# Mean of g from ScalarE's sums of the turned rows, y scaled when it is centred, and row tile 2 joining later

### What is the reference?

```python
h = jnp.maximum(_layernorm(x, axis=-1), 0.0)        # x: (8192, 256) f32, eps 1e-5
x = x + _L0_gnn_ref(h, adj, W_fc, b_fc, w_att, b_att)

def _L0_gnn_ref(X, A, W_fc, b_fc, w_att, b_att):
    H = X @ W_fc + b_fc
    d = H.shape[1]                                  # 256
    s_src = H @ w_att[:d]
    s_dst = H @ w_att[d:]
    scores = s_src[:, None] + s_dst[None, :] + b_att
    scores = jnp.where(A > 0, scores, jnp.float32(-1e9))   # A: (8192, 8192) int32
    alpha = jax.nn.softmax(scores, axis=1)
    return alpha @ H
```

### What does the change do?

GpSimd's sums of g go. ScalarE's move of the turned tiles out of PSUM now applies the relu and also sums each row of what it moves (`y_sums`); at the end VectorE reduces these and spreads them (`mean_row`), and two products with `w_ext` give the mean of g. Since that needs final y, rstd (and the negated mean times rstd) is computed before centring and applied there, by both engines; the stores of g are plain copies, two tiles at a time. One reciprocal and three operations replace the earlier Newton sequence, and `neg_mean` becomes its fifth step. TensorE turns all four tiles of a group before it multiplies them. The order of statistics and early mask steps is given by new tables, with 21 early steps where there were 17. The first row tiles' pieces take row tiles 0 and 1 alone up to tile 12; row tile 2 takes tiles 0 to 15 in the piece that ends at 16 (`JOIN`). In the part that is not shown, tiles are declared in the new shapes, the checks on the value range move ahead of `es`, and the wait for the mean moves into `epilogue`, ahead of the operation that uses it.

```diff
@@ -58,11 +58,11 @@
 RING = 4
 UNROLL = 8
 FIRST_ROWS = 3
-PAIRS_G = GT // 2
-STATS_AFTER = {0: (1,), 1: (2,), 2: (3,), 3: (4, 5), 4: (6,), 5: (7, 8), 6: (9,), 7: (10,), 9: (11,), 11: (12,), 12: (13,), 13: (14,), 14: (15,)}
-EARLY_STEPS = [0] * 7 + [2, 3, 2, 3, 1, 1, 1, 1, 3]
+JOIN = 16
+STATS_BEFORE = {1: (2,), 2: (3,), 3: (4,), 4: (5,), 5: (6, 7), 6: (8,), 7: (9, 10), 8: (11, 12), 10: (13,), 11: (14,), 12: (15,)}
+EARLY_STEPS = [0] * 9 + [3, 2, 2, 2, 4, 4, 4]
...
@@ -323,31 +323,9 @@
             for i in range(RAW_TILES):
                 load_tile(i, i)
-            pool.wait_ge(g_ready, GT)
-            nc.gpsimd.tensor_copy(g_part[:], g_ext[:, 0:GT, 0:D]).then_inc(part_sum, GT)
-            def add_group(g):
-                for n in range(GT):
-                    pool.wait_ge(g_ready, GT * g + n + 1)
-                    pool.wait_ge(part_sum, GT * (g - 1) + n + 1)
-                    nc.gpsimd.tensor_tensor(g_part[:, n], g_part[:, n], g_ext[:, GT * g + n, 0:D], ALU.add).then_inc(part_sum, 1)
-            with pool.Fori(1, 7) as g:
-                add_group(g)
-            pool.wait_ge(masked, F)
-            load_tile(RAW_TILES, 0)
-            with pool.Fori(7, 12) as g:
-                add_group(g)
-            pool.wait_ge(masked, 2 * F)
-            load_tile(RAW_TILES + 1, 1)
-            with pool.Fori(12, NG) as g:
-                add_group(g)
-            for n, other in ((0, 1), (2, 3)):
-                pool.wait_ge(part_sum, NT)
-                nc.gpsimd.tensor_tensor(g_part[:, n], g_part[:, n], g_part[:, other], ALU.add).then_inc(part_sum, 1)
-            pool.wait_ge(part_sum, NT + 2)
-            nc.gpsimd.tensor_tensor(g_sum, g_part[:, 0], g_part[:, 2], ALU.add).then_inc(g_sum_ready, 1)
+            for i in range(RAW_TILES, AHEAD):
+                pool.wait_ge(masked, F * (i - RAW_TILES + 1))
+                load_tile(i, i % RAW_TILES)
             def next_tile(i, slot):
@@ -365,40 +343,29 @@
             pe.wait_ge(ident_ready, 2)
-            def turn(w, m):
-                q = 2 * PAIRS_G * w + m
-                g, k = 2 * w + m // PAIRS_G, m // PAIRS_G % 2
-                if m % PAIRS_G == 0:
-                    pe.wait_ge(y_dve, DC * (g + 1))
-                else:
-                    pe.wait_ge(y_act, (GT - DC) * (g + 1))
-                wait(pe, yt_ready, q - 1)
-                for n in range(2):
+            def turn(g, k):
+                pe.wait_ge(y_dve, DC * (g + 1))
+                pe.wait_ge(y_act, (GT - DC) * (g + 1))
+                wait(pe, yt_ready, KH * g)
+                for h in range(KH):
+                    for n in range(GT):
+                        mm = nc.tensor.transpose(turn_acc[:, h, n * P:(n + 1) * P], y[:, k, n, h * P:(h + 1) * P], ident[:])
+                    mm.then_inc(yt_psum, 1)
+            def times_w(g, k):
+                pe.wait_ge(yt_ready, KH * (g + 1))
+                for n in range(GT):
+                    wait(pe, g_ready, GT * (g - 1) + n + 1 + (n + 1) % 2)
                     for h in range(KH):
-                        mm = nc.tensor.transpose(turn_acc[:, m % 2, n * D + h * P:n * D + (h + 1) * P],
-                                                 y[:, k, m % PAIRS_G * 2 + n, h * P:(h + 1) * P], ident[:])
-                mm.then_inc(yt_psum, 1)
-            def times_w(w, m):
-                q = 2 * PAIRS_G * w + m
-                pe.wait_ge(yt_ready, q + 1)
-                for n in range(2):
-                    t = 2 * q + n
-                    wait(pe, g_ready, t - GT + 1)
-                    for h in range(KH):
-                        mm = nc.tensor.matmul(g_acc[:, (2 * m + n) % GT, 0:NE], y_t[:, m % 2, n * D + h * P:n * D + (h + 1) * P], w_ext[:, h],
+                        mm = nc.tensor.matmul(g_acc[:, n, 0:NE], y_t[:, k, h, n * P:(n + 1) * P], w_ext[:, h],
                                               start=(h == 0), stop=(h == KH - 1))
                     mm.then_inc(g_psum, 1)
-            def two_groups(w, last=False):
-                for m in range(2 * PAIRS_G):
-                    if not (last and m == 2 * PAIRS_G - 1):
-                        turn(w, m + 1)
-                    times_w(w, m)
             turn(0, 0)
             pe.wait_ge(w_ready, 1)
-            two_groups(0)
+            for g in range(2):
+                turn(g + 1, (g + 1) % 2)
+                times_w(g, g)
             pe.wait_ge(w_sq_ready, 1)
             pe.wait_ge(consts, 2)
@@ -406,13 +373,22 @@
                 mm = nc.tensor.matmul(side_acc[:, 0, 0:D], ones_n[:], w_sq[:, k], start=(k == 0), stop=(k == KH - 1))
             mm.then_inc(norms_psum, 1)
             with pe.Fori(1, NG // 2 - 1) as w:
-                two_groups(w)
-            two_groups(NG // 2 - 1, last=True)
+                for k in range(2):
+                    turn(2 * w + k + 1, 1 - k)
+                    times_w(2 * w + k, k)
+            turn(NG - 1, 1)
+            times_w(NG - 2, 0)
+            times_w(NG - 1, 1)
             pe.wait_ge(extremes_ready, 3)
             nc.tensor.transpose(side_acc[0:3, 0, 0:P], extremes[:], ident[:]).then_inc(extremes_turned, 1)
             pe.wait_ge(max_step, 2)
             nc.tensor.matmul(extremes_all, ones_n[0:3, :], max_diag[:], start=True, stop=True).then_inc(extremes_all_ready, 1)
+            pe.wait_ge(mean_rows_ready, KH)
+            for h in range(KH):
+                mm = nc.tensor.matmul(side_acc[:, 1, 0:D], mean_rows[:, h], w_ext[:, h, 0:D], start=(h == 0), stop=(h == KH - 1))
+            mm.then_inc(g_mean_psum, 1)
             def products(bank, slot, t):
@@ -434,17 +410,17 @@
                 pe.wait_ge(es_ready, 3)
                 for first, end in PIECES:
                     pe.wait_ge(lo_dve, end)
-                    for row in range(FIRST_ROWS):
+                    for row in range(FIRST_ROWS if end >= JOIN else FIRST_ROWS - 1):
                         if first == 0:
                             pe.wait_ge(transposed, F * (row + 1))
-                        for t in range(first, end):
+                        begin = first
+                        if end == JOIN and row == FIRST_ROWS - 1:
+                            pe.wait_ge(transposed, F * FIRST_ROWS)
+                            begin = 0
+                        for t in range(begin, end):
                             mm = products(row, row, t)
                         if end == NT:
                             mm.then_inc(summed, 1)
-                    if end == NT - LAST_PIECE:
-                        pe.wait_ge(g_sum_ready, 1)
-                        nc.tensor.matmul(side_acc[:, 1, 0:D], ones_n[:], g_sum, start=True, stop=True).then_inc(g_mean_psum, 1)
                 def row_tile(i, bank, slot):
@@ -498,63 +474,62 @@
                 nc.scalar.activation(std[:, bass.ds(GT * g, GT)], mean_var[:, bass.ds(g, 1), :, 1], ACT.Sqrt, bias=eps[:, 0:1]).then_inc(std_ready, 1)
             def centre(g, k, n):
-                act.wait_ge(neg_mean_ready, g + 1)
-                wait(act, yt_psum, PAIRS_G * (g - 1))
+                act.wait_ge(rstd_step, RSTD_STEPS * (g + 1))
+                wait(act, yt_psum, KH * (g - 1))
                 nc.scalar.activation(y[:, k, n], g_ext[:, bass.ds(GT * g + n, 1), 0:D], ACT.Relu,
-                                     bias=neg_mean[:, bass.ds(g, 1), n - DC:n - DC + 1]).then_inc(y_act, 1)
-            def turned_y(q, slot):
-                act.wait_ge(yt_psum, q + 1)
-                wait(act, g_psum, 2 * (q - 1))
-                nc.scalar.activation(y_t[:, slot], turn_acc[:, slot], ACT.Copy).then_inc(yt_ready, 1)
-            def scaled_g(g, n):
-                act.wait_ge(g_psum, GT * g + n + 1)
-                act.wait_ge(rstd_step, RSTD_STEPS * (g + 1))
-                nc.scalar.activation(g_ext[:, GT * g + n, 0:NE], g_acc[:, n, 0:NE], ACT.Copy, scale=rstd[:, bass.ds(GT * g + n, 1)]).then_inc(g_ready, 1)
-            def group(w, k, last=False):
-                g = 2 * w + k
-                turned_y(PAIRS_G * g, 0)
-                if not last:
-                    deviation(g + 1)
-                scaled_g(g - 1, 2)
-                scaled_g(g - 1, 3)
-                if not last:
-                    centre(g + 1, 1 - k, 2)
-                turned_y(PAIRS_G * g + 1, 1)
-                scaled_g(g, 0)
-                scaled_g(g, 1)
-                if not last:
-                    centre(g + 1, 1 - k, 3)
+                                     bias=neg_mean[:, bass.ds(g, 1), n - DC:n - DC + 1], scale=rstd[:, bass.ds(GT * g + n, 1)]).then_inc(y_act, 1)
+            def turned_y(g, k):
+                for h in range(KH):
+                    act.wait_ge(yt_psum, KH * g + h + 1)
+                    wait(act, g_psum, GT * (g - 1))
+                    nc.scalar.activation(y_t[:, k, h], turn_acc[:, h], ACT.Relu, accum_out=y_sums[:, h, bass.ds(g, 1)]).then_inc(yt_ready, 1)
+            def stored_g(g, m):
+                act.wait_ge(g_psum, GT * g + 2 * m + 2)
```

(165 more changed lines are left out.)

### What does the profiler show before the change?

One profiled execution on the slowest core, in us unless ns is written; L12 is line 12 of the kernel. 1 busy time (PEld: TensorE's weight loads), 2 busy tenths in 40 slices (PEclk: granted clock), 3 DMA queues, 4 the chain that ended last, 5 costly groups with the idle time before them and its releaser, 6 DMA issues.

```text
span 1023.6 us, 22601 instructions
## 1 busy us (share of the span) xinstructions
PE 982.0 (96%) x8585; PEld 870.3 (85%) x8585; DVE 758.6 (74%) x1380; ACT 91.0 (9%) x213; POOL 192.6 (19%) x326
## 2 busy tenths in 40 slices
PE   6969599999999999999999999999999999999997
PEld 5757388888888888888888888888888888888886
DVE  7899979998777787777787777777777877777611
ACT  5747640000000000000000000000000000000000
POOL 0896201211111111111101111111111111100000
PEclk9979699999999999999999999999999999999999
DMA  9996538999988889888888888898888898860000
GB/s 307 204 213 123 103 61 171 221 223 221 186 163 165 163 176 179 162 163 164 167 180 172 162 165 164 169 182 165 164 163 164 174 181 162 163 139 20 20 10 12
DMA packets 64486, 160.34 MB, mean 157 GB/s; under 512 B 6608, under 2 KB 31568, under 8 KB 64464
## 3 DMA queue, kind: packets, MB, share of 16 engines
q0 software_dynamic: 36864, 134.23, 68.8%
q1 hardware_dynamic: 26896, 25.18, 8.2%
q10 hardware_dynamic: 704, 0.66, 0.2%
HBM read 285.87 MB, written 8.39 MB: 287 GB/s over the span
## 4 chain that ended last, share of the span: by engine, by line
PE 89%; DVE 5%; SPq 2%; DMA 2%; issue 2%; ACT 0%; POOL 0%; ACTq 0%; DVEq 0%
PE acc L424 44%; PE acc L421 44%; SPq L264 2%; DMA raw<-adj 1%; DVE late L652 1%; DMA g_mem<-x 1%; DVE mask L697 1%; DVE turned L702 1%; DVE stats L606 1%; PE acc L389 1%; DVE newton L619 0%; ACT g_mem L567 0%; DVE rstd L626 0%; DVE newton L623 0%; POOL raw L246 0%
## 5 line engine op out<-in xcount | busy, mean ns | idle before, releaser
L424 PE MATMUL acc<-g_mem,turned 128*128 128x258 f16 x4096 | 897.6, 274 | 10.9 <-DVE turned L702 7.3
L421 PE MATMUL acc<-g_mem,turned 128*128 128x256 f16 x4096 | 897.2, 273 | 0.0
L424 PEld LDWEIGHTS acc<-g_mem,turned 128*128 128x128 fp8e4 x4096 | 401.6, 98 | 62.1 <-DVE turned L702 7.8
L421 PEld LDWEIGHTS acc<-g_mem,turned 128*128 128x128 fp8e4 x4096 | 401.7, 98 | 47.3
L697 DVE TENSOR_SCALAR mask<-raw 128x2048 fp8e4<-128x2048 bf16 x256 | 303.8, 1249 | 7.5 <-ACT late L580 6.8
L246 POOL DMA_DIRECT2D raw<-adj x256 | 139.3, 545 | 700.7 <-DVE mask L697 658.8
L702 DVE STREAM_TRANSPOSE turned<-mask 128x512 int32<-128x512 int32 x256 | 246.4, 1019 | 0.0
L780 DVE COPY e_sums<-acc 128x2 f32<-128x2 f32 x64 | 10.1, 158 | 230.0 <-PE acc L424 229.8
L389 PE MATMUL acc<-w_ext,y_t 128*128 128x258 f32 x256 | 65.8, 403 | 0.0
L389 PEld LDWEIGHTS acc<-w_ext,y_t 128*128 128x128 f32 x256 | 49.7, 204 | 6.7
L333 POOL TENSOR_TENSOR g_part<-g_part,g_mem 128x256 f32<-128x256 f32 x60 | 49.5, 851 | 10.2 <-ACT g_mem L514 9.1
(11 more groups left out here) (63 smaller groups left out, 121.9 us busy)
## 6 DMA issues: line engine op xcount, KB each, us to landing
raw<-adj POOLq DMA_DIRECT2D x256, 512.0 KB, 9.2
late<-x SPq DMA_DIRECT2D x64, 128.0 KB, 7.6
out<-late SPq DMA_DIRECT2D x64, 128.0 KB, 6.9
g_mem<-x SPq DMA_DIRECT2D x15, 512.0 KB, 8.6
g_mem<-x SPq DMA_DIRECT2D x2, 256.0 KB, 5.0
w_ext<-L_gnn_W_fc ACTq DMA_DIRECT2D x1, 256.0 KB, 4.7
wa_b<-L_gnn_w_att ACTq DMA_DIRECT2D x1, 256.0 KB, 5.5
b_all<-L_gnn_b_fc ACTq DMA_DIRECT2D x1, 128.0 KB, 6.5
```

The source lines that it names most:

```text
L421: return nc.tensor.matmul(acc[:, bank, 0:D], turned_t, low[:, t], start=False, stop=False)
L424: return nc.tensor.matmul(acc[:, bank, 0:D + 2], turned_t, high_e[:, t], start=(t == 0), stop=(t == NT - 1))
```

### How fast was the old version?

| What | Value |
| --- | --- |
| Time, median of 3 runs | 1024.39 us (1024.27 to 1024.44) |
| The profiled execution | 1025.39 us, its span 1023.6 us |
| Busy | PE 982.0 us (96%), DVE 758.6 (74%), ACT 91.0 (9%), POOL 192.6 (19%) |
| Chain that ended last | PE 89%, DVE 5%, SPq 2%, DMA 2% |
| Products L424 and L421, 4096 each | 897.6 and 897.2 us busy (the two overlap), idle before L424 10.9, of it 7.3 for DVE L702 |
| Products with x w_ext L389, 256 | 65.8 us busy |
| Turning y L378, 128 | 21.9 us busy |
| Masks L697, 256 | 303.8 us busy, mean 1249 ns |
| Sums of g on GpSimd L333, 60 | 49.5 us busy, mean 851 ns |
| Low parts L772, 64 | 25.7 us busy, mean 477 ns |
| 100 to 110 us | PE busy 4.25 of 10, DVE 6.58; granted clock 0.80 |
| 110 to 120 us | PE busy 2.70 of 10, DVE 10.00; granted clock 0.50 |

### Faster or slower?

The kernel now needs 1.7% less time.

The kernel after takes 1007.59 us (1007.17 to 1008.16), the kernel before beside it 1024.41 us: a ratio of 0.9834, interval 0.9819 to 0.9849, 16.8 us less. The two profiled spans are 1005.4 and 1023.6 us, 18.2 apart.

A forecast was written before the change was run, and what follows sets the result against it. TensorE's products, some 896 us, were taken to set the end, with VectorE pacing the opening. From 1024.4 us, 13 came off for the opening and 5 for the products' side: 1006 us, 8 in 10 between 997 and 1015.

The forecast's parts named there:

- TensorE's product stage costs the same and only its start and first feeding can move: Products, to the end: TensorE runs 8192 products at about 0.109 us, some 896 us; only their start and early feeding move.
- the sums slowed VectorE and VectorE paced the opening: Before the products: TensorE waits 21.5 us for centred tiles; VectorE, slowed by GpSimd's adds of g, sets the pace.
- where I had 24: Up to 102 us, VectorE time given back: about 9 us in masks, 6 in centrings, 9 in Newton steps and negated means.
- 2700 ns: Opening: a mask's time on VectorE while GpSimd adds up g, beside a mean of 1249 ns on the page.
- the opening would gain 13 us: Opening, up to the last g: it comes at about 89 us in place of 102, a gain of 13 us.
- the 22 us of freed VectorE time: Opening: some 27 us given back to VectorE, less 4.5 for four more early mask or transpose steps, 22 at most.
- 9 us for TensorE's own work and for rstd ahead of centring: Opening: TensorE's some 70 us at full speed and the longer rstd chain reduce the 22 us freed to 13 gained.
- the products' side would gain 5 us: After the last g: row tile 2 joining at tile 16 removes its transpose wait; less new waits, 5 us gained.
- the cost of VectorE's low parts and of row tile 3: First products: low parts, 0.48 us each, hold two rows back about 5 us; row tile 3 may wait 1 or 2.
- the 10.9 us: Early products of the kernel before: TensorE stood 10.9 us for row tile 2's transposes, resuming at half clock at 117.4.
- the 6 us that I had kept as they were: Between last g and first products: products begin about 6 us after the last g, as before the change.
- the longer chain, by stalling each of 16 groups for 1.5 us: Opening, rival: statistics-rstd-centring chain stalls 16 groups 1.5 us more each, beyond freed VectorE time; about 1029 us; slower 0.03.

### Why was the prediction right in its sum and not in its parts?

The forecast was 1006 us (997 to 1015) with a chance of 0.94 for faster; measured were 1007.59 us against 1024.41. The main cause of the gain is that GpSimd's running sums of g are gone. The kernel before with these sums, and what waited on them, left out took 1006.92 us against 1024.75, and the kernel after with them put back took 1026.43 us. The shifts are 17.8 and 18.8 us, and the rest of the change, with the sums in, left the kernel 0.14% slower than before. In the kernel before, no engine but GpSimd waited for one of these sums, so what they cost came as longer VectorE operations.

- That TensorE's product stage costs the same and only its start and first feeding can move: right. Its two product lines are busy 895.6 and 895.5 us after, 897.6 and 897.2 before.
- That the sums slowed VectorE and VectorE paced the opening: right. With the sums left out of the kernel before, the last g moved from 101.9 to 85.2 us. The freed time was near the forecast too: up to 104 us its masks, centrings, Newton steps and negated means took some 22 us more than they would at the lengths without the sums, where I had 24. The picture of how was wrong. I took 2700 ns for the slowed length of each early mask; one of the six took 8.40 us, beside a run of twelve sums without a gap, and the other five 1.21 to 1.83. With the sums put back into the kernel after, the early masks up to 75 us kept 1211 ns; the three Newton steps and the negated mean, 4 or 2 elements each, were busy 24.6 us up to the first product against 9.4, and one of them took 5.50 us, as long as a run of eight sums. So most of the VectorE operations that were held were held for about one sum or less, and single ones for a run of sums. The Trainium skill, "SBUF — State Buffer", section "Who interferes with whom", says that VectorE and GpSimd share a pair of ports under an exclusive lock, and that a VectorE instruction with two SBUF inputs contends with a GpSimd one that reads SBUF. The trace agrees: the Newton step has two such inputs and took 5.50 us, while the statistics operation, with one input, had a mean of 400 ns in before's opening and 398 in after's. The mask, held for 8.40 us, has one input, so two are not a condition for being held. If the pair were passed on after each GpSimd instruction, VectorE would be held for one sum of some 0.7 us; in these two places it stood through eight and more sums in a row.
- That the opening would gain 13 us: it gained 8.7, from 101.9 to 93.2. The mis-sized term is what I took off the 22 us of freed VectorE time, 9 us for TensorE's own work and for rstd ahead of centring; measured it is some 13. The sums alone out gave 16.7, so the rest of the change takes back 8.0. Nearly all of that is there at the start: by 30 us TensorE had been busy 13.58 us in the kernel after, against 20.29 in the kernel before and 20.63 in that without the sums, and its first transposes began at 11.83 us in place of 9.05. The first early mask of the kernel after came at 50.0 us, so the four more early steps are not what cost these 7.0 us. Which part belongs to rstd ahead of centring, which to the order of the statistics and which to turning four tiles at once was not separated.
- That the products' side would gain 5 us: it gained 9.5. The step that failed is the cost of VectorE's low parts and of row tile 3, for which I charged 5 us and then 1 or 2. TensorE waited 1.5 us for low parts behind its first product, and not at all for row tile 3. On the other side I had misread the 10.9 us as a wait for row tile 2's transposes alone: 7.3 us were that, and 3.6 stood before the first product, inside the 6 us that I had kept as they were. I also gave nothing for the fact that four early steps made ahead of the last g no longer stand in front of the low parts. Of the 9.5 us, some 2.6 are row tile 2's late joining (1010.14 us with row tile 2 in from the first piece, against 1007.59). With that alone undone the wait for row tile 2's transposes was 3.3 us, where it had been 7.3 before the change. In the kernel before without the sums, where seven such steps still follow, the joining gave 0.5 us, which is within the scatter of its runs. That the fewer steps gave most of the remainder is read from these waits and not shown, as no run moved them alone.
- Two errors of 4 us, of opposite sign, cancelled, so the total was near by luck as much as by reading. The rest of the change moved some 8 us from the products' first stretch into the opening: the sums taken out alone began the products at 91.1 us and ended the span at 1005.4; the kernel after began them at 98.5 and ended it at 1005.4 too.
- That the longer chain, by stalling each of 16 groups for 1.5 us, could make the kernel slower, 1029 us: it did not. The 7.0 us were lost by 30 us, and from 30 to 60 us TensorE was busy 30.00 of 30. Only with the sums left in did the kernel come near that time, 1026.43 us.

### What carries over to other kernels?

Before giving an idle GpSimd elementwise work beside a busy VectorE, look at the timeline of both: here 60 sums of 0.85 us, off the critical path by themselves, cost 18 us. A mean in the groups can hide one operation that stood for 7 us, so minimum, median and maximum belong beside it. And when a change does several things, run its smallest part alone: here one part gave everything, and the others moved time from one stage into the next.

### What was not expected of the hardware?

- In two places a VectorE operation stood behind many GpSimd operations in a row: 8.40 us for a mask that takes 1.21, and 5.50 us for a step that takes 0.15. GpSimd's sums went on at 0.72 and 0.69 us each beside it. In the run of 24 sums from 40.33 to 61.24 us of before the sums took 0.87 each and no VectorE operation stood so long. What makes the difference stays open.
- VectorE's statistics (400 ns) and its transposes (mean 1037 ns up to 104 us in before, 1029 with the sums out) were not slowed in the same stretches.
- TensorE's granted clock stood at 0.66 to 0.92 in three of before's 10 us stretches between 50 and 80 us, where it waited for centred tiles, and at 1.00 in all of after's from 10 to 90. So part of what the sums cost came as TensorE at the 1.2 GHz level.
